# LayerNorm statistics on GpSimd, the scan's input on VectorE, and the first feed-forward beside the second weight sweep

### Which function is being tuned?

```python
def layernorm0(x):  # eps 1e-5, over the last axis
    return (x - mean(x)) / sqrt(var(x) + eps)

def attn(x):        # x: (16, 2048, 1024)
    r = sigmoid(x @ W_r.T); i = sigmoid(x @ W_i.T)
    log_a = 8.0 * r * log_sigmoid(lambd)
    a = exp(log_a)
    b = sqrt(maximum(1 - exp(2 * log_a), 0)) * (i * x)
    return linear_scan(a, b)            # h[t] = a[t] * h[t-1] + b[t]

def absmean(W):     # ternary weights
    Ws = W / (mean(abs(W)) + 1e-6)
    return sign(Ws) * minimum(round(abs(Ws)), 1)

def ffn(x):         # W_fc: (4096, 1024), W_proj: (1024, 4096)
    h = gelu(x @ absmean(W_fc).T)
    h = layernorm(h) * ln_w + ln_b
    return h @ absmean(W_proj).T

x = x + attn(layernorm0(x))
y = x + ffn(layernorm0(x))
```

### Which lines change?

Four things are moved. In the attention loop the copy and the square for the statistics of chunks 0 to 6 go from VectorE to GpSimd (chunk 7 stays), and the product `t_b`, the scan's input, goes from GpSimd to VectorE. In pass 0 all 32 feed-forward blocks stand beside the steps of the second weight sweep, where 24 stood in the first sweep and 8 in the second, and the square `gsq` of those blocks goes to GpSimd. In the first sweep the eight tiles of the second LayerNorm are made in every second step of the first sixteen, where they were made in the first eight. The body of a feed-forward block is otherwise the same.

```diff
--- before.py
+++ after.py
@@ -287,7 +287,7 @@
         setfree(key, tln2)
         return tln2
 
-    def emit_prep2a_mid(xb, tok_bc2, tok_i7, tok_gbl, emit_ffn_h):
+    def emit_prep2a_mid(xb, tok_bc2, tok_i7, tok_gbl):
         nonlocal tok_wfc, tok_thrp
         ln2_toks = {}
         b.wait("tensor", gfc_state["last"])
@@ -330,10 +330,8 @@
             red_p = b.emit("scalar", lambda E, st2=st2, i=i:
                            E.activation(st2, st2, AF.Abs, accum_out=accp[:, i:i + 1]), inc="s")
             setfree(("tstg", sl), red_p)
-            if i < ND:
-                ln2_toks[i] = emit_ln2_tile_one(i, xb, tok_bc2, tok_i7, tok_gbl)
-            if i >= 8:
-                emit_ffn_h(i - 8, ln2wait=(ln2_toks[5], ln2_toks[7]) if i == 8 else None)
+            if i % 2 == 0 and i // 2 < ND:
+                ln2_toks[i // 2] = emit_ln2_tile_one(i // 2, xb, tok_bc2, tok_i7, tok_gbl)
         tok_wfc = tok_wfc_pc[3]
         b.wait("tensor", red_p)
         tok_thrp = emit_thr(accp, 1, 3)
@@ -554,12 +552,14 @@
 
     def emit_ln2_stat_chunk(k, xbuf, c):
         sl = c % 2
-        usewait("vector", ("xbr", sl))
-        tA = b.emit("vector", lambda E, c=c, sl=sl, xb=xbuf: E.tensor_copy(xbr[:, sl * T:(sl + 1) * T], xch(xb, c)), inc="v")
-        b.wait("vector", tA)
-        tsq = b.emit("vector", lambda E, sl=sl:
+        eng, inc = ("gpsimd", "g") if c < 7 else ("vector", "v")
+        b.wait(eng, tok_x1_of[c])
+        usewait(eng, ("xbr", sl))
+        tA = b.emit(eng, lambda E, c=c, sl=sl, xb=xbuf: E.tensor_copy(xbr[:, sl * T:(sl + 1) * T], xch(xb, c)), inc=inc)
+        b.wait(eng, tA)
+        tsq = b.emit(eng, lambda E, sl=sl:
                      E.tensor_tensor(sqr[:, sl * T:(sl + 1) * T], xbr[:, sl * T:(sl + 1) * T],
-                                     xbr[:, sl * T:(sl + 1) * T], ALU.mult), inc="v")
+                                     xbr[:, sl * T:(sl + 1) * T], ALU.mult), inc=inc)
         b.wait("tensor", tsq)
         if c == 0:
             usewait("tensor", ("pS",))
@@ -688,12 +688,12 @@
             b.wait("scalar", tvm)
             tst = b.emit("scalar", lambda E, q=q: E.activation(
                 t_q[:, q * T:(q + 1) * T], t_q[:, q * T:(q + 1) * T], AF.Exp), inc="s")
-            b.wait("gpsimd", tst)
-            b.wait("gpsimd", tok_ln1)
-            b.wait("gpsimd", tok_ln1g)
-            usewait("gpsimd", ("t_b", q))
-            tgb = b.emit("gpsimd", lambda E, q=q, e=e: E.tensor_tensor(
-                t_b[:, q * T:(q + 1) * T], t_q[:, q * T:(q + 1) * T], lnch(e), ALU.mult), inc="g")
+            b.wait("vector", tst)
+            b.wait("vector", tok_ln1)
+            b.wait("vector", tok_ln1g)
+            usewait("vector", ("t_b", q))
+            tgb = b.emit("vector", lambda E, q=q, e=e: E.tensor_tensor(
+                t_b[:, q * T:(q + 1) * T], t_q[:, q * T:(q + 1) * T], lnch(e), ALU.mult), inc="v")
             setfree(("t_q", q), tgb)
             b.wait("vector", tgb)
             init = 0.0 if (k % 4 == 0) else carry[:, e:e + 1]
@@ -712,60 +712,11 @@
                 emit_ln2_stat_chunk(k, xb, e - 1)
 
         tstat2 = emit_ln2_stat_chunk(k, xb, ND - 1)
-        gs_toks = {}
-        ffn_state = {"tu": None}
-
-        def emit_ln3_stat(h):
...
-        def emit_ffn_h(h, ln2wait=None):
...
-            geng, ginc = ("vector", "v")
-            b.wait(geng, tge)
-            usewait(geng, ("gsq", h % 3))
-            tgs = b.emit(geng, lambda E, h=h: E.tensor_tensor(
-                gsq[:, (h % 3) * T:(h % 3 + 1) * T], gch(h), gch(h), ALU.mult), inc=ginc)
-            gs_toks[h] = (tge, tgs)
-            if h >= 2:
-                emit_ln3_stat(h - 2)
-
         tok_bc2 = rows_and_bcast(tstat2, 2, rs_t, mb_t, prev_read=tok_ln1, prev_read_g=tok_ln1g)
         if k == 0:
-            tok_ln2 = emit_prep2a_mid(xb, tok_bc2, tok_ri[(k, ND - 1)][1], tok_gb_last, emit_ffn_h)
+            tok_ln2 = emit_prep2a_mid(xb, tok_bc2, tok_ri[(k, ND - 1)][1], tok_x1_of[ND - 1])
         else:
-            lt = [emit_ln2_tile_one(c, xb, tok_bc2, tok_ri[(k, ND - 1)][1], tok_gb_last)
+            lt = [emit_ln2_tile_one(c, xb, tok_bc2, tok_ri[(k, ND - 1)][1], tok_x1_of[ND - 1])
...
@@ -785,30 +736,64 @@
...
+        b.wait("tensor", tok_ln2[0])
+        b.wait("tensor", tok_ln2[1])
         if k > 0:
-            b.wait("tensor", tok_ln2[0])
-            b.wait("tensor", tok_ln2[1])
             b.wait("tensor", tok_wfc)
-            for h in range(NH):
-                emit_ffn_h(h)
         else:
             for i3 in range(3):
                 emit_prep2b_load(i3)
-            for j in range(8):
-                emit_ffn_h(24 + j)
-                emit_prep2b_load(j + 3)
-                emit_prep2b_piece(j)
-                if j >= 2:
-                    emit_prep2b_fold(j - 2)
-            for j in range(8, NH):
-                if j + 3 < NH:
-                    emit_prep2b_load(j + 3)
-                emit_prep2b_piece(j)
-                emit_prep2b_fold(j - 2)
...
+        for h in range(NH):
...
+            geng, ginc = ("gpsimd", "g") if k == 0 else ("vector", "v")
+            b.wait(geng, tge)
+            usewait(geng, ("gsq", h % 3))
+            tgs = b.emit(geng, lambda E, h=h: E.tensor_tensor(
+                gsq[:, (h % 3) * T:(h % 3 + 1) * T], gch(h), gch(h), ALU.mult), inc=ginc)
+            gs_toks[h] = (tge, tgs)
+            if k == 0:
+                if h + 3 < NH:
+                    emit_prep2b_load(h + 3)
+                emit_prep2b_piece(h)
+                if h >= 2:
+                    emit_prep2b_fold(h - 2)
+            if h >= 2:
+                tq3 = emit_ln3_stat(h - 2)
```

More of the change, by code:

```diff
@@ L796, in build_nc, with emit_ln3_stat @@
                 emit_prep2b_load(i3)
-            for j in range(8):
-                emit_ffn_h(24 + j)
-                emit_prep2b_load(j + 3)
-                emit_prep2b_piece(j)
-                if j >= 2:
-                    emit_prep2b_fold(j - 2)
-            for j in range(8, NH):
-                if j + 3 < NH:
-                    emit_prep2b_load(j + 3)
-                emit_prep2b_piece(j)
-                emit_prep2b_fold(j - 2)
+        gs_toks = {}
+        def emit_ln3_stat(h):
+            tge2, tgs2 = gs_toks[h]
+            b.wait("tensor", tge2)
+            b.wait("tensor", tgs2)
+            if h == 0:
+                usewait("tensor", ("pS",))
+                usewait("tensor", ("pQ",))
+            b.emit("tensor", lambda E, h=h: E.matmul(pS[:, :], ones_bf[:, :], gch(h),
+                                                     start=(h == 0), stop=(h == NH - 1)))
+            tq = b.emit("tensor", lambda E, h=h: E.matmul(pQ[:, :], ones_bf[:, :],
+                                                          gsq[:, (h % 3) * T:(h % 3 + 1) * T],
+                                                          start=(h == 0), stop=(h == NH - 1)), inc="pe")
+            setfree(("gsq", h % 3), tq)
+            return tq
@@ new lines, in build_nc @@
+        for h in range(NH):
+            bank = h % 4
+            if k == 0:
+                b.wait("tensor", tok_wfc_pc[h // 8])
+            usewait("tensor", ("pool", bank))
+            for d in range(ND):
+                fn = lambda E, h=h, d=d, bank=bank: E.matmul(
+                    pool[bank][:, :], wfc_q[:, d * H + h * 128: d * H + h * 128 + 128], lnch(d),
+                    start=(d == 0), stop=(d == ND - 1))
+                if d == ND - 1:
+                    tu = b.emit("tensor", fn, inc="pe")
+                else:
+                    b.emit("tensor", fn)
+            b.wait("scalar", tu)
+            tge = b.emit("scalar", lambda E, h=h, bank=bank: E.activation(
+                gch(h), pool[bank][:, :], AF.Gelu), inc="s")
+            setfree(("pool", bank), tge)
+            tok_gelu[(k, h)] = tge
+            geng, ginc = ("gpsimd", "g") if k == 0 else ("vector", "v")
[4 more added lines that the diff above has]
+            gs_toks[h] = (tge, tgs)
+            if k == 0:
+                if h + 3 < NH:
[5 more added lines that the diff above has]
+                tq3 = emit_ln3_stat(h - 2)
@@ L808, in build_nc @@
         tq3 = emit_ln3_stat(NH - 2)
         tq3 = emit_ln3_stat(NH - 1)
-        tu = ffn_state["tu"]
         prev_rs3 = tok_yev.get((k - 1, ND - 1)) if k >= 1 else None
```

### What does the profiler show before the change?

One profiled execution on the slowest core, in us unless ns is written; L12 is line 12 of the kernel. 1 busy time (PEld: TensorE's weight loads), 2 busy tenths in 40 slices (PEclk: granted clock), 3 DMA queues, 4 the chain that ended last, 5 costly groups with the idle time before them and its releaser, 6 DMA issues.

```text
span 2371.2 us, 20075 instructions; the slowest of 8 cores (2360.9 to 2371.2 us)
## 1 busy us (share of the span) xinstructions
PE 1528.2 (64%) x6052; PEld 617.8 (26%) x6052; DVE 988.6 (42%) x1537; ACT 617.7 (26%) x1013; POOL 236.9 (10%) x228
## 2 busy tenths in 40 slices
PE   0334365335849686786759584958496767858597
PEld 0111121001314232332324131423142323323243
DVE  1423763644552444325441544144524443254413
ACT  0165340001322133222312232223221332223220
POOL 1211210111010100101010101010101001010100
PEclk9766686557979888897979796979798888979798
DMA  7454784662302121312221131123031313122203
GB/s 189 143 191 143 222 283 135 192 160 65 113 9 98 45 94 49 98 45 67 76 98 34 47 107 44 54 67 98 22 98 45 89 53 98 45 62 80 63 27 124
DMA packets 103745, 223.67 MB, mean 94 GB/s; under 512 B 34516, under 2 KB 34516, under 8 KB 103640
## 3 DMA queue, kind: packets, MB, share of 16 engines
q1 hardware_dynamic: 91352, 178.34, 23.7%
q0 software_dynamic: 12288, 44.05, 6.5%
HBM read 192.98 MB, written 29.37 MB: 94 GB/s over the span
## 4 chain that ended last, share of the span: by engine, by line
PE 44%; DVE 22%; ACT 12%; DMA 9%; issue 9%; POOL 3%; DVEq 1%; ACTq 0%; SPq 0%; POOLq 0%
PE pool L742 18%; PE pY L487 9%; PE pool L618 6%; DMA xb<-wfct 3%; DVE t_b L700 3%; POOL t_b L695 3%; PE pS L725 2%; PE pQ L727 2%; DVE ln_bf L590 2%; DVE tmp L588 2%; DMA wp_sc<-qn_buf 2%; DVE tmp L284 2%; DVE ln_bf L286 2%; PE pS L461 2%; ACT t_a L659 2%
## 5 line engine op out<-in xcount | busy, mean ns | idle before, releaser
L742 PE MATMUL pool<-ln_bf,wfc_q 128*128 128x512 bf16 x2048 | 512.2, 397 | 143.2 <-DVE ln_bf L286 99.8
L487 PE MATMUL pY<-g_sb,wp_sl 128*128 128x512 bf16 x2048 | 472.5, 392 | 64.1 <-DVE tmp L509 47.2
L742 PEld LDWEIGHTS pool<-ln_bf,wfc_q 128*128 128x128 bf16 x2048 | 206.3, 101 | 418.7 <-issue 197.6
L758 DVE TENSOR_TENSOR gsq<-g_sb 128x512 bf16<-128x512 bf16 x256 | 109.1, 426 | 455.8 <-ACT g_sb L751 424.7
L487 PEld LDWEIGHTS pY<-g_sb,wp_sl 128*128 128x128 bf16 x2048 | 205.0, 100 | 325.5 <-issue 98.6
L751 ACT ACTIVATE g_sb<-pool 128x512 bf16<-128x512 f32 x256 | 152.4, 595 | 386.5 <-PE pool L742 386.4
L618 PE MATMUL pool<-ln_bf,wr_sl 128*128 128x512 bf16 x512 | 161.2, 472 | 113.7 <-DVE ln_bf L590 113.7
L653 ACT ACTIVATE t_r<-pool 128x512 f32<-128x512 f32 x64 | 38.1, 595 | 510.3 <-PE pool L618 510.3
L567 PE MATMUL pS<-xbr,ones_bf 128*128 128x512 bf16 x64 | 30.1, 470 | 209.3 <-DVE sqr L561 209.3
L676 DVE SCALAR_TENSOR_TENSOR t_q<-t_a 128x512 f32<-128x512 f32 x64 | 44.3, 692 | 270.4 <-ACT t_a L664 270.4
L695 POOL TENSOR_TENSOR t_b<-t_q,ln_bf 128x512 f32<-128x512 f32 x64 | 73.8, 1153 | 774.0 <-ACT t_q L689 774.0
(11 more groups left out here) (117 smaller groups left out, 1611.1 us busy)
## 6 DMA issues: line engine op xcount, KB each, us to landing
wp_sl<-wp_sc SPq DMA_DIRECT2D x128, 512.0 KB, 4.0
xb<-x SPq DMA_DIRECT2D x8, 2048.0 KB, 11.2
wr_sl<-wr_sc SPq DMA_DIRECT2D x64, 256.0 KB, 3.3
wi_sl<-wi_sc SPq DMA_DIRECT2D x64, 256.0 KB, 3.4
xb<-wfct SPq DMA_DIRECT2D x32, 512.0 KB, 5.9
xb<-wfct POOLq DMA_DIRECT2D x32, 512.0 KB, 5.5
y<-xb SPq DMA_DIRECT2D x8, 2048.0 KB, 7.2
t_a<-wpt SPq DMA_DIRECT2D x16, 512.0 KB, 5.3
```

Source lines behind the costliest of these rows:

```text
L487: fn = lambda E, kh=kh, sl=sl, bank=bank, first=(kh == 0), last=last: E.matmul(pY[bank][:, :], wp_sl[:, sl * 2048 + (kh % 16) * 128: sl * ...
L742: fn = lambda E, h=h, d=d, bank=bank: E.matmul(pool[bank][:, :], wfc_q[:, d * H + h * 128: d * H + h * 128 + 128], lnch(d), start=(d == 0) ...
L758: tgs = b.emit(geng, lambda E, h=h: E.tensor_tensor(gsq[:, (h % 3) * T:(h % 3 + 1) * T], gch(h), gch(h), ALU.mult), inc=ginc)
```

### What were the times without the change?

| what | us |
|---|---|
| median of 2 runs (2375.16 to 2408.37) | 2391.76 |
| the profiled execution | 2372.78 |
| its span (slowest of 8 cores; the others from 2360.9) | 2371.2 |
| TensorE busy with matmuls | 1528.2 (64%) |
| VectorE busy | 988.6 (42%) |
| ScalarE busy | 617.7 (26%) |
| GpSimd busy | 236.9 (10%) |
| share of the chain that ended last: PE / DVE / ACT / DMA / issue / POOL | 44 / 22 / 12 / 9 / 9 / 3% |

### Faster or slower?

Run time went down by 6.6%.

The changed kernel took 2228.28 us (median of 11 runs) against 2385.01 us before (median of 10 runs): ratio 0.9339, 95% interval 0.9298 to 0.938. The ratio leaves out executions in which one die ran at a lower clock than the other, the medians do not. The forecast was 2302 us, with a range of 2262 to 2348.

What follows compares the result with a forecast made beforehand. The prediction took a serial chain through VectorE's queue to bound the attention loop, with TensorE as the next limit. Its terms: 2372.8 - 67 - 24 + 12 + 8 = about 2302 us, range 2262 to 2348.

Steps and rivals of the forecast that it cites:

- I forecast 11.5: Attention loop, passes 1 to 7: TensorE as next limit, an iteration falls from 13.4 to 11.5 us, 67 us saved.
- a loss of 12 us forecast: Second weight sweep, pass 0: 32 steps with a block at 4.8 us, 154 us against 142 before.
- with contention perhaps 4.8: Second weight sweep: TensorE's 4.0 us a step raised to perhaps 4.8 for contention.
- Pass 0's attention loop: Pass 0: an iteration falls from 15.5 to about 11.5 us with gaps, ScalarE busy 9.6; six iterations save 24 us.
- as the forecast had it: First weight sweep, pass 0: held by its loads, so removing the feed-forward blocks was given no gain.
- The strongest way to the other side: Attention loop keeps 13 us, second sweep takes 232 instead of 142: about 2463 us; chance of slower 0.06.
- the allowance: Whole kernel: slower VectorE operations beside GpSimd may cost another 8 us.

### Why was the prediction wrong?

The direction and the main mechanism were right, the size was not: the forecast gain was 71 us, the spans of the two profiled executions differ by 144.5, so 74 us were missing.

**What made the kernel faster.** VectorE runs its program in order, and in the attention loop the copy and square for chunk e-1's statistics stood behind the whole chain of chunk e. TensorE's statistics matmuls waited for them, and the next R product waited behind those, so each iteration paid the full latency from R to scan. Issuing the two operations right behind the x1 that they read, with every operation left on its engine, alone took the kernel from 2380.0 to 2247.6 us (ratio 0.945, interval 0.9393 to 0.9508). Which engine does them hardly counts: the changed kernel with the statistics on VectorE, issued early, took 2228.7 us against 2228.3 with them on GpSimd, and only its passes 1 to 7 were 7 us longer. GpSimd helps only as long as `t_b` isn't in its queue ahead of them: with `t_b` put back there the time was 2315.0 us and an iteration 12.43 us; with the statistics behind the chain on VectorE again, 2319.5 us and 12.51. The Trainium skill ("TensorE: Matmul & The Clock Gate", section "Architectural detail: the array is 16× 32×32, not 1× 128×128") states that ScalarE and VectorE are strict FIFO, and GpSimd core by core within the engine; these traces agree: neither VectorE nor GpSimd started the copy ahead of the waiting chain in its queue.

**The step that failed first: 11.5 us for an iteration of the attention loop in passes 1 to 7 ("I forecast 11.5").** The prediction took TensorE as the next limit, which was right. The price came from TensorE's busy time, 56.49 us in five iterations or 11.3 each, with 0.2 added. That time was read from a stretch with gaps: its granted clock was 0.97, since some R products, each behind a wait for the statistics, ran at the lower of the clock's two levels (1.2 and 2.4 GHz). In the kernel before, the eight matmuls of an R took 3.33 us in some iterations and 1.74 in others. Without the gaps the clock was granted at 1.00 throughout and the same 250 matmuls took 53.90 us. The iteration measured 10.79 us in place of 13.4, so the term was 35 x 2.6 (five iterations in seven passes) = 92 us, not 67: 25 us too little.

**The loop's end was left out, and with it the move of `t_b`.** The sum counted five iterations a pass and nothing behind them. From the last R of the loop to the feed-forward, pass 4 went from 40.0 to 36.9 us: that R ran at the higher clock (about 1.6 us less), `t_b` became shorter (1.16 to 0.70 us and one hand-over less), and the statistics of the last chunk but one were done by then. With half a microsecond at the loop's start this is what the seven passes and the end gained beyond the middle of the loop, 115.8 - 92 = 24 us. Of the whole stage 14 us came with `t_b` on VectorE, to which the sum had given nothing: with the order alone changed the stage took 1696.0 us, with `t_b` on VectorE as well 1682.4.

**The second weight sweep was priced on the wrong side: a loss of 12 us forecast, a gain of 14.2 measured.** That a block would no longer stand in VectorE's serial loop was right: with `gsq` put back on VectorE the kernel took 2355.6 us, and every step of the sweep ran one after the other. The forecast then let TensorE limit a step to 4.0 us, "with contention perhaps 4.8": 32 x 4.8 = 154 us. A step took 4.0 (128.0 us from the first step's weights to the sweep's end, over 32). The 0.8 us for contention, which no row gave, is the 26 us that this term missed.

That the bare 4.0 came out is luck. It was TensorE's busy time at a granted clock of 0.71, in the very loop that was to go. With that loop gone the clock was 0.93 and TensorE was busy 95.69 us in 376 matmuls, about 3.1 us a step. No single engine sets the new step: in the chain of this stretch the writes of the ternary weights to DRAM hold 28%, the blocks' products 19%. The kernel before needed 3.5 us for a step without a block, with those writes at 56% of its chain, so a block now costs about half a microsecond.

**What held.** Pass 0's attention loop gained 27 us (24 forecast), in part by luck. The forecast let an iteration fall from 15.5 to about 11.5 us, with ScalarE and its gaps as the limit; from R to R it fell from 15.0 to 10.4, and the longest piece of its chain is now the loads of W_fc (31%), ahead of ScalarE's sums over them (14%). The first sweep is set by its transfers: the loads of W_fc hold 63% of its chain before and 75% after. With TensorE's 59.07 us of work in it taken away altogether, it took 121.5 us instead of 118.8, so the blocks had been free there, as the forecast had it. GpSimd did hold VectorE back, but off the chain, so the 8 us set aside in the sum for slower VectorE operations do not show.

**The strongest way to the other side, a loop that keeps its 13 us and 32 steps of 7.2 us, did not come about.** Its second half was real for one choice that the change avoided: `gsq` left on VectorE brings steps of 8.2 us and 127 us in all.

The terms together: 25 for the iteration, 24 for the loop's ends, 26 for the second sweep, 8 for the allowance, 3 for pass 0's loop, less 3.5 for the first sweep and what follows the second, and less 9 us by which the start was longer, with unchanged code, on the one core that was the slowest after: 74 us.

### What carries over to other kernels?

When a loop's period is the latency of one chain, look for an operation that is ready early but issued late on an in-order engine, and move it forward in that engine's program before giving it to another engine; here one call moved within VectorE's program gave most of the gain. Price the new limit of a loop at the clock that it will have without its gaps, by the duration of the same instruction where it runs without waits, not by its busy time between the gaps; where that clock isn't known, both make a range (after the change it was 1.00 in pass 4's loop, 0.93 in the second sweep and 0.73 in pass 0's loop). When operations are exchanged between two engines, check the queue order on both: either of the two moves in the loop without the other left it serial.

### What did the runs show of the hardware?

A VectorE operation that reads two tiles from SBUF and a GpSimd operation that reads SBUF delay each other: the one that starts second is slowed. Timeline of the changed kernel, pass 4, VectorE and GpSimd at the end of an iteration in the middle of the loop and, in the last two lines, of the last one:

```profile
1306.54 0.68 DVE L505 TENSOR_TENSOR tmp<-pY,rs_t 128x512 f32<-128x512 f32 x1
...
1307.34 0.75 DVE L507 SCALAR_TENSOR_TENSOR tmp<-rm_t,wbar_pp,tmp 128x512 f32<-128x512 f32 x1
1308.20 1.33 DVE L511 SCALAR_TENSOR_TENSOR xb<-tmp,c_pp,xb 128x512 f32<-128x512 f32 x1
...
1306.82 0.61 POOL L558 CAST xbr<-xb 128x512 bf16<-128x512 f32 x1 [8.62 <-DVE xb L705]
1307.57 1.42 POOL L561 TENSOR_TENSOR sqr<-xbr 128x512 bf16<-128x512 bf16 x1
...
1340.07 1.47 DVE L507 SCALAR_TENSOR_TENSOR tmp<-rm_t,wbar_pp,tmp 128x512 f32<-128x512 f32 x1 [0.47 <-DVE tmp L505]
...
1339.95 1.04 POOL L561 TENSOR_TENSOR sqr<-xbr 128x512 bf16<-128x512 bf16 x1
```

In the middle of the loop L507 started before the square and took its usual 0.75 us; the square took 1.42, where it takes 1.03 at its shortest; and L511, which started within the square, took 1.33, where it took 0.75 in the kernel before, with GpSimd idle there. In the last iteration the square started first, by 0.12 us: it took 1.04, and L507 took 1.47. Both delayed VectorE operations ended about 0.55 us after the square did, so of their usual 0.75 only 0.2 fell beside it. L505, with one input from PSUM, took its usual 0.68 beside GpSimd's copy. In the kernel with `t_b` on GpSimd, where the square started within VectorE's scan, it took 1.76 on average.

The Trainium skill ("SBUF — State Buffer", section "Who interferes with whom") says that a VectorE instruction with two SBUF inputs contends with a GpSimd instruction that reads SBUF, and one with at most one, outside the two-port modes, does not; these rows agree. It calls the contention an exclusive lock, and says of VectorE's two-port modes that whoever issues first has the SBUF ports that the two engines share for the whole instruction while the other fully blocks. The rows agree with that for these operations too, up to the 0.2 us. In the middle of the changed loop the contention costs nothing, since TensorE is busy there without a gap.
